# A cross-network kernel whose 32 equal steps become 33, with a half step at either end and more gathers ahead of GpSimd's first product

## The diff under test

The first step takes 32 rows (the first half of the last 64 of the batch) and a new, last step the other 32; the 31 between keep 64. Loads, products and contractions of the two short steps run over half the columns. All three layers of the first step are put ahead of layer 1 of the second, with x chosen by a matmul for seven units in place of five. GpSimd gathers 72 times before its first product in place of 56, and makes no product in step 0, nor in layer 1 of steps 1 and 2. Sums over the last block are made in parts, the banks of the accumulators and the places of the small dense net are shifted to the new order, and the result's buffer takes the place of a weight tile no longer needed.

```diff
-STEPS = BATCH // STEP_B
-STEPS_PER_BLOCK = STEPS // BLOCKS
+STEPS = BATCH // STEP_B + 1
+STEPS_PER_BLOCK = BLOCK // STEP_B
...
+def places(s):
+    return ROWS_LO // 2 if s in (0, STEPS - 1) else ROWS_LO
+def first_place(s):
+    return ROWS_LO // 2 if s == STEPS - 1 else 0
+def run(s):
+    return DLOW * places(s)
+def half_columns(s):
+    return ROWS_HI * run(s)
+def part(s):
+    return (s + 1) % STEPS_PER_BLOCK
+def block_of(s):
+    return (s - 1) // STEPS_PER_BLOCK if s > 0 else BLOCKS - 1
+GATHER_ORDER = [(s, i) for s in range(STEPS) for i in range(places(s))]
...
 RING, POOL_RING = 4, 2
-FIRST_STEPS, EARLY, PER_UNIT = 3, 8, 4
+FIRST_STEPS, EARLY, PER_UNIT = 3, 32, 4
 TOP1, TOP2 = 512, 256
 Z_COLS = 3 * HID
...
 def group_order():
-    order = [(0, 0), (0, 1), (1, 0)]
-    for t in range(STEPS):
+    order = [(0, 0), (1, 0), (0, 1), (2, 0), (0, 2), (1, 1)]
+    for t in range(1, STEPS):
         order += [(1, t + 1)] if t + 1 < STEPS else []
         order += [(0, t + 2)] if t + 2 < STEPS else []
         order += [(2, t)]
 GROUPS = group_order()
 GROUP = {key: n for n, key in enumerate(GROUPS)}
-UNITS = [(layer, s, g) for layer, s in GROUPS for g in range(1 if layer == 0 else HALVES)]
-UNITS.insert(3, UNITS.pop(1))
-SELECTED = 5
+UNITS = [(0, 0, 0), (1, 0, 0), (1, 0, 1), (2, 0, 0), (0, 1, 0), (2, 0, 1), (1, 1, 0), (1, 1, 1), (0, 2, 0)]
+SPLIT = 7
+UNITS += [(layer, s, g) for layer, s in GROUPS[6:] for g in range(1 if layer == 0 else HALVES)]
+SELECTED = 7
 def banks(layer, s):
     t = {0: s - 2, 1: s - 1, 2: s}[layer]
-    return [1 - t % 2, 2] if layer == 0 else [t % 2]
+    if (layer, s) == (2, 0):
+        return [0]
+    return [t % 2, 2] if layer == 0 else [1 - t % 2]
 def bank_free(layer, s):
...
 def pool_ops(layer, s, g):
-    if layer == 0 or (layer, s) == (1, 0) or (layer, s, g) == (1, 1, 0):
+    if layer == 0 or s == 0 or (layer, s) in ((1, 1), (1, 2)):
         return []
     if g == 1 or (layer == 2 and s % 4 == 3):
         return [(ROT - 1, 1)]
 PIECES = [(key, 0, len(vec_ops(*key))) for key in UNITS]
-PIECES[2:4] = [(UNITS[2], 0, 2), PIECES[3], (UNITS[2], 2, 4)]
+PIECES[SPLIT:SPLIT + 2] = [(UNITS[SPLIT], 0, 1), PIECES[SPLIT + 1], (UNITS[SPLIT], 1, 4)]
 VEC = {key: n for n, key in enumerate((*key, i) for key, first, end in PIECES for i in range(first, end))}
...
 def small_work():
-    work = {(2, 2 * c, 1): ("fold01", c) for c in range(BLOCKS)}
+    work = {(2, 2 * c + 1, 1): ("fold01", c) for c in range(BLOCKS)}
     for q in range(BLOCKS // 2 - 1):
-        t = 4 * q + 4
+        t = 4 * q + 5
         places = [(2, t, 0), (1, t + 2, 0), (2, t + 1, 0), (1, t + 3, 0), (1, t + 4, 0), (2, t + 3, 0), (1, t + 5, 0)]
         if q == BLOCKS // 2 - 2:
             places = [(2, t, 0), (1, t + 2, 0), (1, t + 2, 1), (2, t + 1, 0), (2, t + 1, 1), (1, t + 3, 0), (1, t + 3, 1)]
...
             write_scratch(0, [0])
             for s in range(FIRST_STEPS):
-                if s == 1:
+                if s > 0:
                     write_scratch(s, [0])
                 if s == 2:
-                    write_scratch(s)
                     load_quad(s)
                 for j in range(ROT):
                     load_rot(s, j)
...
         @block.gpsimd
         def _(pool):
-            def gather(s, i):
+            def gather(n):
+                s, i = GATHER_ORDER[n]
                 if i == 0:
                     pool.wait_ge(rows_ready, 1 if s == 0 else 2)
                     if s >= EMBS:
                         pool.wait_ge(x0t_ready, s - EMBS + 1)
                 nc.gpsimd.indirect_dma_start(emb[s % EMBS][:, i, :], None, tables,
-                                             bass.IndirectOffsetOnAxis(ap=idx[:, s, i:i + 1], axis=0)
+                                             bass.IndirectOffsetOnAxis(ap=idx[:, n:n + 1], axis=0)
                                              ).then_inc(gathered[s % EMBS], 16)
             def product(layer, s, g, i):
...
             def add_halves(layer, c):
-                pool.wait_ge(evacuated, GROUP[layer, 2 * c + 1] + 1)
+                pool.wait_ge(evacuated, GROUP[layer, 2 * c + 2] + 1)
                 if c > 0:
                     pool.wait_ge(top_written, TURN["fold01", c - 1] + 1)
                 pattern = [[STEPS_PER_BLOCK * BANK, P], [RUN, STEPS_PER_BLOCK * ROWS_HI], [1, RUN // 2]]
-                nc.gpsimd.tensor_tensor(out=xsum[layer][:, :, :], in0=bass.AP(xs[layer], 0, pattern),
+                nc.gpsimd.tensor_tensor(out=xsum[layer][:, 0, :, :], in0=bass.AP(xs[layer], 0, pattern),
                                         in1=bass.AP(xs[layer], RUN // 2, pattern), op=ALU.add
                                         ).then_inc(summed[layer], 1)
+            def add_last_halves(layer, s):
+                pool.wait_ge(evacuated, GROUP[layer, s] + 1)
+                rows = [[STEPS_PER_BLOCK * BANK, P], [run(s), ROWS_HI], [places(s), DLOW // 2], [1, places(s)]]
+                out = xsum[layer][:, 1, (s != STEPS - 2) * ROWS_HI:(s != STEPS - 2) * ROWS_HI + ROWS_HI, :]
+                nc.gpsimd.tensor_tensor(out=out.rearrange("p q (d b) -> p q d b", b=ROWS_LO)[:, :, :, first_place(s):
+                                                                                          first_place(s) + places(s)],
+                                        in0=bass.AP(xs[layer], part(s) * BANK, rows),
+                                        in1=bass.AP(xs[layer], part(s) * BANK + run(s) // 2, rows), op=ALU.add
+                                        ).then_inc(last_summed[layer], 1)
+            def add_block(layer, c):
+                if c < BLOCKS - 1:
+                    add_halves(layer, c)
+                else:
+                    add_last_halves(layer, STEPS - 2)
+                    add_last_halves(layer, STEPS - 1)
...
-            for s in range(FIRST_STEPS):
-                for i in range(GATHERS):
-                    gather(s, i)
-            n = FIRST_STEPS * GATHERS
-            while n < FIRST_STEPS * GATHERS + EARLY:
-                gather(n // GATHERS, n % GATHERS)
+            n = 0
+            while GATHER_ORDER[n][0] < FIRST_STEPS:
+                gather(n)
                 n += 1
-            for layer, s, g in UNITS[UNIT[1, 1, 0]:]:
+            for layer in range(2):
+                add_last_halves(layer, 0)
+            for _ in range(EARLY):
+                gather(n)
+                n += 1
+            add_block(0, 0)
+            for layer, s, g in UNITS[UNIT[2, 1, 0]:]:
                 if layer == 0:
                     continue
                 for i in range(len(pool_ops(layer, s, g))):
                     product(layer, s, g, i)
-                for _ in range(min(PER_UNIT, STEPS * GATHERS - n)):
-                    gather(n // GATHERS, n % GATHERS)
+                for _ in range(min(PER_UNIT, len(GATHER_ORDER) - n)):
+                    gather(n)
                     n += 1
-                if (layer, s, g) == (1, 1, 1):
-                    add_halves(0, 0)
-                if (layer, g) == (2, 1) and s % 2 == 1 and s + 1 < STEPS:
-                    add_halves(0, (s + 1) // 2)
-                if (layer, g) == (2, 0) and s % 2 == 0:
-                    add_halves(1, s // 2)
+                if (layer, g) == (2, 1) and s % 2 == 0 and s + 2 < STEPS:
+                    add_block(0, s // 2)
+                if (layer, g) == (2, 0) and s % 2 == 1:
+                    add_block(1, s // 2)
...
                         dve.wait_ge(rot_in[s % SETS][j], 16 * (s // SETS + 1))
                 if n >= RING:
                     dve.wait_ge(zv_used, n + 1 - RING)
-                nc.vector.tensor_tensor(out=zv[:, n % RING, 0:tiles, :],
-                                        in0=bass.AP(x_ps[slot(unit)], 0, [[STEP, P], [0, tiles], [1, STEP]]),
-                                        in1=rot[s % SETS][:, first:first + tiles, :], op=ALU.mult
+                columns = [[1, STEP]] if half_columns(s) == BANK else [[BANK, DHIGH], [1, half_columns(s)]]
+                nc.vector.tensor_tensor(out=by_halves(zv[:, n % RING, 0:tiles, 0:2 * half_columns(s)], s),
+                                        in0=bass.AP(x_ps[slot(unit)], 0, [[STEP, P], [0, tiles], *columns]),
+                                        in1=by_halves(rot[s % SETS][:, first:first + tiles, 0:2 * half_columns(s)], s), op=ALU.mult
                                         ).then_inc(zv_ready, 1)
...
-                act.wait_ge(gathered[s % EMBS], 16 * GATHERS * (s // EMBS + 1))
+                act.wait_ge(gathered[s % EMBS], 16 * gathers(s))
                 if s >= X0TS:
                     act.wait_ge(scratch_written[s % X0TS], rows_written(s - X0TS))
                     act.wait_ge(sq_ready, s - X0TS + 1)
-                nc.scalar.activation(x0t[s % X0TS][:, :, :].rearrange("p h (d b) -> p h d b", d=DLOW),
-                                     emb[s % EMBS][:, :, :].rearrange("p b (h d) -> p h d b", h=DHIGH), ACT.Copy
```

(112 more changed lines are left out.)

75 lines of the change are left out of this document (41 added, 34 removed).

## The program it belongs to

```python
# B, M, D = 2048, 32, 16; three layers of 64
e = jnp.stack([tbl_f[ids[:, f]] for f in range(32)], axis=1)      # B x 32 x 16
xk = x0 = e
for W in (W0, W1, W2):
    xk = relu(einsum('bmd,bhd,mhk->bkd', x0, xk, W))
    outs.append(sum(xk, axis=2))
h = concatenate([concatenate(outs, axis=1), dense_ctx], axis=1)   # B x (192 + 16)
h = maximum(h @ W_top1 + b_top1, 0)                               # 512
h = maximum(h @ W_top2 + b_top2, 0)                               # 256
y = h @ W_top3
```

## Where the time went without the edit

| | |
|---|---|
| profiled execution | 1163.36 us, span 1161.6 us |
| TensorE (PE) busy | 1112.3 us, 96% |
| VectorE (DVE) busy | 1097.6 us, 94% |
| GpSimd (POOL) busy | 944.7 us, 81% |
| ScalarE (ACT) busy | 322.4 us, 28% |
| VectorE's products, L462 | 524, mean 2132 ns |
| GpSimd's gathers, L390 | 512, mean 953 ns |
| GpSimd's products, L404 | 125, mean 3329 ns |
| chain that ended last | PE 78%, POOL 9%, DVE 5% |
| granted TensorE clock | full in every stretch |

### Its profile

One profiled execution on the slowest core, in us unless ns is written; L12 is line 12 of the kernel. 1 busy time (PEld: TensorE's weight loads), 2 busy tenths in 40 slices (PEclk: granted clock), 3 DMA queues, 4 the chain that ended last, 5 costly groups with the idle time before them and its releaser, 6 DMA issues.

```text
span 1161.6 us, 17395 instructions
## 1 busy us (share of the span) xinstructions
PE 1112.3 (96%) x6796; PEld 495.4 (43%) x6796; DVE 1097.6 (94%) x566; ACT 322.4 (28%) x525; POOL 944.7 (81%) x676
## 2 busy tenths in 40 slices
PE   1799999999999999999999999999999999999998
PEld 0333333334444443444444444444444444444556
DVE  0699999999999999999999999999999999999995
ACT  1022322232223232232223332322233232323222
POOL 7778888888888888888888888888888888885530
PEclk9999999999999999999999999999999999999999
DMA  3677567666556677556767755776765676766330
GB/s 107 233 254 243 170 196 234 229 229 219 159 199 219 226 228 248 166 174 209 243 213 244 218 174 181 224 234 218 247 197 165 192 239 220 237 211 197 124 73 1
DMA packets 117281, 232.12 MB, mean 200 GB/s; under 512 B 22304, under 2 KB 48048, under 8 KB 117200
## 3 DMA queue, kind: packets, MB, share of 16 engines
q1 hardware_dynamic: 64144, 160.97, 39.7%
q10 hardware_dynamic: 36672, 65.82, 19.5%
q0 software_dynamic: 16384, 4.23, 3.2%
HBM read 157.00 MB, written 8.40 MB: 142 GB/s over the span
## 4 chain that ended last, share of the span: by engine, by line
PE 78%; POOL 9%; DVE 5%; issue 3%; DMA 2%; SPq 1%; ACT 0%; ACTq 0%; POOLq 0%; DVEq 0%
PE acc L695 71%; DVE zv L462 5%; POOL zp L404 5%; POOL emb L390 4%; PE top_ps L823 2%; DMA rot<-x_rows 2%; PE acc L744 1%; PE top_ps L810 1%; PE top_ps L813 1%; SPq L334 1%; PE top_ps L768 1%; SPq L315 0%; DMA x_rows<-x0t 0%; PE top_ps L831 0%; POOL x_sum L415 0%
## 5 line engine op out<-in xcount | busy, mean ns | idle before, releaser
L462 DVE TENSOR_TENSOR zv<-x_ps,rot 128x2048 f32<-128x2048 f32 (+1 forms) x524 | 1077.9, 2132 | 35.7 <-DMA rot<-x_rows 20.9
L695 PE MATMUL acc<-zv,w_sb 128*64 128x512 f32 x3380 | 766.0, 593 | 4.6 <-DVE zv L462 3.8
L390 POOL DMA_INDIRECT emb<-tables,idx x512 | 488.2, 953 | 141.0 <-issue 131.3
L695 PEld LDWEIGHTS acc<-zv,w_sb 128*64 128x64 f32 x3380 | 275.8, 137 | 404.7 <-issue 335.4
L404 POOL TENSOR_TENSOR zp<-rot,x_rep 128x1024 f32<-128x1024 f32 x125 | 416.1, 3329 | 36.3 <-DMA x_rep<-x_sb 19.9
L528 ACT ACTIVATE x_ps<-x_rep 128x1024 f32<-128x1024 f32 x125 | 128.0, 1024 | 238.6 <-DVE zv L462 118.7
L695 PE MATMUL acc<-zp,w_sb 128*64 128x512 f32 x716 | 178.4, 594 | 7.8 <-POOL zp L404 7.8
L695 PE MATMUL acc<-zv,w 128*64 128x256 f32 x1024 | 120.2, 387 | 5.4 <-DVE zv L462 5.3
L695 PEld LDWEIGHTS acc<-zp,w_sb 128*64 128x64 f32 x716 | 54.8, 137 | 109.9 <-issue 81.3
L583 ACT ACTIVATE x_sb<-acc 128x256 f32<-128x256 f32 (+1 forms) x96 | 40.2, 453 | 200.4 <-PE acc L695 200.4
L695 PEld LDWEIGHTS acc<-zv,w 128*64 128x64 f32 x1024 | 71.2, 138 | 52.6 <-DVE zv L462 13.2
(11 more groups left out here) (54 smaller groups left out, 189.4 us busy)
## 6 DMA issues: line engine op xcount, KB each, us to landing
rot<-x_rows SPq DMA_DIRECT2D x256, 512.0 KB, 9.7
x_rep<-x_sb ACTq DMA_DIRECT2D x250, 256.0 KB, 4.1
quad<-x_rows SPq DMA_DIRECT2D x30, 512.0 KB, 3.8
emb<-tables,idx POOLq DMA_INDIRECT x512
x_rows<-x0t SPq DMA_DIRECT2D x248, 32.0 KB
w_sb<-w SPq DMA_DIRECT2D x2, 512.0 KB, 4.8
wt<-w_top SPq DMA_DIRECT2D x1, 512.0 KB, 6.6
wt<-w_top SPq DMA_DIRECT2D x1, 256.0 KB, 5.3
```

The lines of the kernel that those rows point to most:

```text
L390: nc.gpsimd.indirect_dma_start(emb[s % EMBS][:, i, :], None, tables, bass.IndirectOffsetOnAxis(ap=idx[:, s, i:i + 1], axis=0)).then_inc(ga ...
L462: nc.vector.tensor_tensor(out=zv[:, n % RING, 0:tiles, :], in0=bass.AP(x_ps[slot(unit)], 0, [[STEP, P], [0, tiles], [1, STEP]]), in1=rot[s ...
L695: ins = nc.tensor.matmul(acc[bank][HID * ab:HID * ab + HID, 0:width], weights, z[:, ab * BANK + n * width:ab * BANK + (n + 1) * width], st ...
```

## Measured

Change in run time: +0.33%.

The changed kernel takes 1166.84 us, median of eight runs (1164.28 to 1170.31), against 1162.87 us before (eight runs, 1162.67 to 1163.1): a ratio of 1.0033, 95% interval 1.0024 to 1.0042. It is 0.33% slower, and its runs lie 6 us apart where those of before lie 0.4 us apart. One launch of eleven of a later experiment (the ordering copy early alone), at 6723.67 us, is a slow one and counts in no ratio; the median there is 1164.35 us with it and 1164.16 without.

What follows compares the result with a forecast made beforehand. VectorE's stream was taken to bound the kernel until about 300 us, TensorE from there. Terms -11 - 1 + 4.4 + 2.3 + 1.5 + 5 - 2 gave about -1 us: 1161.5 us, range 1155.5 to 1167.

Steps and rivals of the forecast that it cites:

- the end: Last step, half as long: its 1.10 us evacuation and the sum behind it save about 1 us.
- The early start: First products wait for the eighth gather, not the sixteenth: 10.0 us sooner, plus about 1 us from halved data before them.
- the terms for the start: VectorE's stream before TensorE takes over: -11 us earlier start, +4.4 tiles, +2.3 halved operations, +1.5 gap, +5 new waits.
- The waits that follow: VectorE after its early start: net +1.5 us for a second gap, and 5 us of new waits in steps two and three.
- a second gap between layers: Short first step, third layer run with nothing beside it: a gap like the 3.08 us one, both shorter, net +1.5 us.
- late loads: Steps two and three: less work in front to hide the loads and the replicated x, 5 us of new waits.
- the late rows of step three: Third step's ordering copy behind a layer-1 fill of step two: VectorE stands 5 us more, kernel 1167 us; slower had 0.27.
- VectorE's extra work: VectorE before TensorE takes over: 4.4 us for four tiles from GpSimd and about 2.3 us for halving the first step.
- four more tiles: GpSimd gives up seven tiles and makes three's worth more; VectorE gains four of 1.1 us, adding 4.4 us.
- halved operations: First step on VectorE: 1024 columns take 1.22 us against half of 2.21, some 0.11 us twenty times, about 2.3 us.
- GpSimd's gathers: GpSimd reaches its first product with its gathers done, worth perhaps 2 us of TensorE's waits for it.

## Looking back

### Why the prediction was wrong: what cost the time

The forecast was no change, 1161.5 us in a range of 1155.5 to 1167; the kernel took 1166.84, 0.33% slower than 1162.87. The step that failed is the end, which was put at 1 us saved and lost 7.2 us in the profiled execution; a second wait, at the start, was allowed for too little.

**The main cause** is two places where ScalarE, which takes its instructions in order, does something urgent behind something that waits for a DMA. At the end it is the evacuation (the copy out of PSUM that frees a bank for TensorE) of the last half step's layer 1, behind a fill (a copy of x into PSUM). At the start it is the ordering copy (the transposing of gathered rows, from which VectorE's rotated copies are made) of the third full step, behind the loads and fills of x for another step. With the evacuation put first, the kernel took 1164.14 us; with the ordering copy put first, 1164.35; with both, 1161.40, against 1167.01 for the change itself run again. The two are separate, they add up, and together their 5.6 us are more than the whole loss: without them the change is some 1.5 us below the kernel before, though not clearly (ratio 0.9985, interval to 1.0). The trace shows the order at work: an evacuation at 1129.52 us right behind a fill that began at 1128.56, though the bank had been ready since 1126.9. The Trainium skill, "PSUM — Partial Sum Buffer", section "Engine vs sequencer instructions", says that the queue of ScalarE is strictly first in, first out; these rows agree with it.

**The early start: right.** The forecast had the first product 11 us sooner, 10 from gathering half as much; it came at 24.36 in place of 34.76 us, 10.4 sooner. In all, the terms for the start add up to 2.2 us lost, and 2.6 were lost up to an early product of the dense net; since the waits in that sum were too small and the added work too large, as follows, that agreement is luck.

**The waits that follow: right in kind, too small.** It allowed 1.5 us for a second gap between layers and 5 us for late loads. VectorE's idle time up to 120 us grew from 5.7 to 15.3 us, by 9.6. It named the late rows of step three, behind the late ordering copy, as the way to be slower, at 5 us and 1167 us; they cost 2.4 us in the profiled run and 3.1 in the run with the evacuation first, and the move that takes them away is worth 2.7 us. That was half of the answer, given as the less likely case; that its 1167 us is nearly the measured time is luck, since the end made the other half.

**VectorE's extra work: over-counted.** 4.4 us for four more tiles and 2.3 us for halved operations were added to the path, 6.7 us; VectorE's busy time rose by 5.1 us in the whole kernel (1097.6 to 1102.7). With four tiles given back to GpSimd, and the evacuation first, the kernel took 1164.73 us, no faster than the 1164.14 us without: VectorE reached step three sooner and waited 7.5 us for its rows in place of 3.1. Here work ahead of a wait that another engine ends was no term of the sum. What the tiles cost once the rows come early was not measured.

**GpSimd's gathers: right in the waits, wrong in reason.** The forecast gave 2 us for TensorE's waits on GpSimd, which would reach its first product with its gathers done. From an early to a late product of the dense net, eleven apart, the change took 750.52 us and the kernel before 754.96, so it won 4.4 us there. The kernel before shows these waits of TensorE in that stretch, and the change none:

```profile
PE acc L695 <- POOL zp L404: 2.3, 6, 1.2
```

That is 2.3 us in six places; the other 2.1 us stand as busy time of TensorE (752.70 against 750.52) and stay unexplained. The stretch is 750.52 us with GpSimd's early products and the 56 gathers put back too, so it is not what GpSimd gave up ahead of step three that wins it. What of the new order wins it was not taken apart.

**The end: the step that failed.** "The last step is half as long too" was read as 1 us less to drain. In the profiled run the end lost 7.2 us. Layer 2 of the step before the last needs two loads of x, one behind the other in ScalarE's queue: from the evacuation at 1117.66 to the fill at 1128.56 they take 11 us. The half step's layer 1 lets TensorE run only to 1126.9. In the kernel before, the same fill was done at 1114.4 and the full step's layer 1 lasted to 1119.3. So TensorE stood for 3.0 us, and in that execution its granted clock then fell to 0.50, 1.2 of 2.4 GHz, so that 16 products took 6.61 us and not 3.65. With the evacuation first TensorE waits 0.49 us and the products take 3.65 us. Another execution of the changed kernel had a wait of 3.12 us and kept its clock; that makes part of the spread of 1164.3 to 1170.3 us, against 1163.4 to 1164.8 with the evacuation first. Of eighteen executions of the change, the four with the lowest mean granted clock, 0.993 to 0.995, took 1168.1 to 1170.3 us; the five fastest, 1164.3 to 1165.2 us, had 0.997 to 0.999. Some 2 us of the end's loss stay when the wait is gone (the stretch from that late product to the end is 123.2 us with the evacuation first, where 138.2 before less 17.1 for half a step, 121.1, are due), and were not traced further; one piece may be the last evacuation, which starts 0.5 us behind a copy of the dense net.

### What to carry to other kernels

A shorter step at either end is a shorter cover: whatever chain of evacuation, DMA and copy a full step hid has to fit into it, so lay the chain's length (11 us here) beside the new step's before counting the time it saves. In an engine that works in order, look at what each urgent instruction stands behind; moving one of them ahead was worth 2.7 us or more here, over half of the 4.0 us that the change lost. And look whether work added to a nearly full engine stands ahead of a wait that another engine ends: here 4.4 us of it were swallowed by such a wait.

### What the runs showed that was not expected

The same 3 us wait of TensorE was followed by a granted clock of 0.50 over 4 us in one execution, 0.65 in another and 1.00 in a third, of kernels with the same order at the end (0.50 and 1.00 both in the changed kernel itself). An earlier wait of TensorE in the changed kernel, 2.97 us long and ended at 87.31 us, went with 0.80 and 0.86 in the two windows of 5 us from 85 to 95 us. It held nothing up: VectorE's eight products beside it ran back to back, in 17.67 us. So an equal wait may or may not be followed by the lower clock. The Trainium skill, "TensorE: Matmul & The Clock Gate", section "What's actually happening", tells of a clock that is either half or full by how busy the array has been; the two levels agree with the 6.61 and 3.65 us for the same 16 products.

GpSimd's order of gathers and products fits one kernel and not another. In the changed kernel 72 gathers ahead of the first product, in place of 56, cost nothing that the runs show: with 56 and the early products put back it was no faster (1164.73 against 1164.14 us, both with the evacuation first). In the kernel before the same move went with 29 us (1191.91 us): GpSimd stood 22.8 us in front of its first product with the next gathers behind it, and ScalarE's ordering copies then waited for gathers for 231.1 us in all.
